# Delta layer: level products of batch pairs, decay sums and block stores placed earlier, 12 block transfers a turn issued by ScalarE

## What was changed

In the level products two batches (b even and odd) share a PSUM bank: the result of one goes to partitions 0 to 63, that of the other to 64 to 127, and their matmuls alternate. The second product of the first level takes both batches of a pair in one matmul of 128 rows and 128 columns against a block-diagonal `U_second`. At the last level, matmuls use 64 rows instead of 128. TensorE's order becomes: projections 0 to 2, first product of level 0, projection 3, second product, level 1, decay sums of the next turn (into banks 0 to 3), first product of level 2, the norms' matmuls, second product. VectorE does the conv taps of tile 1 between the two halves of level 0. ScalarE exponentiates the decays before `solve`, issues the 8 loads of `U` between the conv tiles 1 and 2, and 4 of the 8 stores of blocks before the root of the output norm. `U_second` is loaded by 8 transfers instead of 4. The last coefficients `Im` of chunk 1 are computed after the blocks are announced.

```diff
         def unit(b, h, c):
-            return b * UC + h * 2 + c
+            return (b % 2 * (B // 2) + b // 2) * UC + h * 2 + c
+        def side(b):
+            return slice(b % 2 * (P // 2), (b % 2 + 1) * (P // 2))
...
+        def store_blocks(engine, of):
+            for r in of:
+                at = slice(r * INNER, (r + 1) * INNER)
+                engine.dma_start(blocks_in[r, :, 0].rearrange("u j i -> j u i"), Bm[at, :, at]).then_inc(blk_stored, 16)
...
# SyncE, move_blocks
-                sp.wait_ge(bi_ready, t * B + B)
-                for r in range(BLK):
-                    at = slice(r * INNER, (r + 1) * INNER)
-                    sp.dma_start(blocks_in[r, :, 0].rearrange("u j i -> j u i"), Bm[at, :, at]).then_inc(blk_stored, 16)
+                sp.wait_ge(bm_ready, t * B + B)
+                store_blocks(sp, range(0, BLK, 2))
...
                 for r in range(1, BLK, 2):
-                    sp.dma_start(U_second[half(r), :, half(r)], blocks_out[r, :, 0].rearrange("u j i -> j u i"))\
-                        .then_inc(u_loaded, 16)
-                sp.wait_ge(u_zero, t + 1)
-                for r in range(BLK):
-                    at = slice(r * INNER, (r + 1) * INNER)
-                    sp.dma_start(U[at, :, at], blocks_out[r, :, 0].rearrange("u j i -> j u i")).then_inc(u_loaded, 16)
+                    for w in range(2):
+                        at = slice(w * (P // 2) + half(r).start, w * (P // 2) + half(r).stop)
+                        sp.dma_start(U_second[at, :, :, at].rearrange("p v i n -> p (v i) n"),
+                                     blocks_out[r, w * (NU // 2):(w + 1) * (NU // 2), 0].rearrange("u j i -> j u i"))\
+                            .then_inc(second_loaded, 16)
...
# TensorE
+            def sum_decays(t, q):
+                pe.wait_ge(raw_done, t * 4 + 4)
+                pe.wait_ge(cur_ready, t + 1)
+                for b in range(B):
+                    pe.matmul(ps[:, b, :], id_bf, neg_bf.unsqueeze(1).to_broadcast([P, UC, P]), start=True, stop=False)
...
+                    done.then_inc(decay_sum, 1)
...
+            def times_first(t, n):
...
+                for pair in range(B // 2):
...
+                    for i in range(UC):
+                        for b in (2 * pair, 2 * pair + 1):
+                            u = unit(b, 0, 0) + i
+                            if n < LV - 1:
+                                done = pe.matmul(half_tile(2 * pair, i)[side(b)], B_second[n][:, u, :], UTs[n][:, u, :],
+                                                 start=True, stop=True)
+                            else:
+                                done = pe.matmul(half_tile(2 * pair, i)[side(b + 1)], Bm[top, u, low], UTs[n][top, u, :],
+                                                 start=True, stop=True)
                     done.then_inc(x_ready, 1)
...
+            def times_second(t, n):
...
+                for pair in range(B // 2):
+                    pe.wait_ge(xs_ready, at + (pair + 1 if n == 0 else 2 * pair + 2))
...
                     for i in range(UC):
                         if n == 0:
+                            done = pe.matmul(bank(2 * pair + 1).rearrange("p (w u n) -> p w u n", w=2, u=UC)[:, :, i, :],
+                                             Xs[n][:, pair, i, :], U_second[:, pair, i, :], start=True, stop=True)
+                            continue
...
             def turn(t, q, more):
                 if more:
                     pe.wait_ge(w_loaded, t * 16 + 32)
-                    for ct in range(4):
+                    for ct in range(3):
...
                         project(t + 1, ct)
-                level(t, 0)
-                level(t, 1)
+                times_first(t, 0)
+                if more:
+                    project(t + 1, 3)
+                times_second(t, 0)
+                times_first(t, 1)
+                times_second(t, 1)
+                if more:
+                    sum_decays(t + 1, 1 - q)
+                times_first(t, 2)
                 if more:
                     norms(t + 1)
-                level(t, 2)
+                times_second(t, 2)
                 solve(t, q, more)
...
# ScalarE
+            def store_half(t):
+                act.wait_ge(bm_ready, t * B + B)
+                store_blocks(act, range(1, BLK, 2))
+            def load_u(t):
+                act.wait_ge(inv_stored, t * 16 + 16)
+                act.wait_ge(u_zero, t + 1)
+                for r in range(BLK):
+                    at = slice(r * INNER, (r + 1) * INNER)
+                    act.dma_start(U[at, :, at], blocks_out[r, :, 0].rearrange("u j i -> j u i")).then_inc(u_loaded, 16)
...
                 if more:
                     act.wait_ge(conv_cur_ready, n + 1)
-                    for ct in range(3):
-                        tap(n, ct)
+                    tap(n, 0)
+                    tap(n, 1)
+                load_u(t)
+                if more:
+                    tap(n, 2)
                     silu(n, o, 0)
...
                 extend_u(t)
+                if more:
+                    decays(n, o)
                 solve(t, q)
                 if more:
-                    decays(n, o)
+                    take_cross(n)
                     root_k(n)
                 squares(t, 0, *range(EARLY, B))
                 squares(t, 1, *range(B))
+                if more:
+                    store_half(n)
                 root_out(t)
...
# VectorE
                     taps(n, 0)
+                take_x(t, 0)
+                if more:
                     taps(n, 1)
-                for m in range(LV):
-                    level(t, m)
+                take_y(t, 0)
+                for m in range(1, LV):
+                    take_x(t, m)
+                    take_y(t, m)
                 solve(t, q, more)
```

More of the change, by code:

```diff
@@ L43, in constants @@
     c[:, C_NEG:C_NEG + P] = np.where(col < row, -1e30, 0.0)
-    c[:, C_MT:C_MT + P // 2] = row // OUTER[0] == np.arange(P // 2) // OUTER[0]
+    c[:, C_MT:C_MT + P // 2] = row % (P // 2) // OUTER[0] == np.arange(P // 2) // OUTER[0]
     c[:, C_BD:C_BD + P] = row // LIN_DH == col // LIN_DH
@@ L235, in delta_layer @@
         U, UTs = sb("U", [P, NU, P]), [sb(f"UT{s}", [P, NU, P // 2]) for s in OUTER]
-        U_second = sb("U_second", [P // 2, NU, P // 2])
-        Xs = [sb("Xs0", [P // 2, NU, P])] + [sb(f"Xs{s}", [P, NU, P // 2]) for s in OUTER[1:]]
+        U_second = sb("U_second", [P, B // 2, UC, P])
+        Xs = [sb("Xs0", [P, B // 2, UC, P])] + [sb(f"Xs{s}", [P, NU, P // 2]) for s in OUTER[1:]]
         vn0, vn0s, rhs1, out_x = (sb(n, [P, B, GQA, P]) for n in ("vn0", "vn0s", "rhs1", "out_x"))
@@ L276, in delta_layer @@
             sem(n) for n in ("ss_ready", "sse_ready", "c_ready", "rk_ready", "z_ready", "z_done", "vt_ready", "v_ready"))
-        decay_sum, decay_ready, kk0_ready, cross_ready, bi0_ready, kk1_ready, bi_ready = (
-            sem(n) for n in ("decay_sum", "decay_ready", "kk0_ready", "cross_ready", "bi0_ready", "kk1_ready", "bi_ready"))
+        decay_sum, decay_ready, kk0_ready, cross_ready, bi0_ready, kk1_ready, bm_ready = (
+            sem(n) for n in ("decay_sum", "decay_ready", "kk0_ready", "cross_ready", "bi0_ready", "kk1_ready", "bm_ready"))
         blk_stored, inv_stored, ut_loaded = sem("blk_stored"), sem("inv_stored"), sem("ut_loaded")
-        blk_loaded, blk_done, u_zero, u_loaded, ut_done = (
-            sem(n) for n in ("blk_loaded", "blk_done", "u_zero", "u_loaded", "ut_done"))
-        packed, x_ready, xs_ready, y_ready, u_ready = (sem(n) for n in ("packed", "x_ready", "xs_ready", "y_ready", "u_ready"))
+        blk_loaded, blk_done, u_zero, u_loaded, second_loaded, ut_done = (
+            sem(n) for n in ("blk_loaded", "blk_done", "u_zero", "u_loaded", "second_loaded", "ut_done"))
+        packed, x_ready, xs_ready, y_ready, u_ready, x_seen = (
+            sem(n) for n in ("packed", "x_ready", "xs_ready", "y_ready", "u_ready", "x_seen"))
         w0_ready, vn0_ready, vn0s_ready, r1_ready, rhs1_ready, w1_ready = (
@@ L321, in half_tile @@
             return ps[:, 4 + b, i * (P // 2):(i + 1) * (P // 2)]
+        def side(b):
+            return slice(b % 2 * (P // 2), (b % 2 + 1) * (P // 2))
+        XS_OF_TURN, XS_BEFORE = 2 + 2 * B, (0, 2, 2 + B)
         ab = ps[:, 4, :].rearrange("p (t n) -> p t n", t=NT)
@@ L442, in norms @@
                 pe.wait_ge(sq_added, t + 1)
-                pe.wait_ge(raw_done, t * 4 + 3)
+                pe.wait_ge(decay_ready, t * B + 1)
                 assert C_LT == C_UT + P
@@ L455, in project_z @@
                         pe.wait_ge(wz_loaded, t * 16 + 16)
-                        pe.wait_ge(raw_done, t * 4 + 4)
+                        pe.wait_ge(decay_ready, t * B + B)
                         if not peeled:
@@ L476, in turn_v @@
                     done.then_inc(vt_ready, 1)
+            def sum_decays(t, q):
[3 more added lines that the diff above has]
```

(148 more changed lines are left out.)

14 lines of the change are left out of this document (1 added, 13 removed).

## The program it belongs to

```python
mixed_qkv = silu(causal_depthwise_conv1d(x @ W_qkv))     # 4 taps
diff = g[..., :, None] - g[..., None, :]                 # g: cumulative log decay of the chunk
decay_mask = exp(diff * tril) * tril
attn = -(einsum('bhcid,bhcjd->bhcij', k_beta, key) * decay_mask)   # strictly lower part
# rows 1..127: a[i] += a[i] @ a, then + I; this is (I - attn)^-1
value_corrected = attn @ v_beta
k_cumdecay = attn @ (k_beta * exp(g)[..., None])
# two chunks in order: v_new, chunk_out, state
out = rmsnorm_gated(core, z, norm_w) @ W_out
```

## Baseline

| what | before |
|---|---|
| median of 3 runs | 1983.1 us (1980.85 to 1987.96) |
| profiled execution, its own time | 1977.17 us |
| its span in the profile | 1975.4 us |
| mean granted clock of TensorE | 0.953 |
| TensorE matmuls busy | 1821.7 us, 92% |
| VectorE busy | 1281.8 us, 65% |
| ScalarE busy | 1005.3 us, 51% |
| one turn of the delta layer (622.3 to 693.3 us): TensorE busy | 70.2 of 71.0 us |

### Profiler output for the unedited kernel

The page is one execution under the profiler, slowest core; times in us unless marked ns, Lnnn a source line. Parts: engine busy times, 40 slices in busy tenths (PEclk is TensorE's granted clock), DMA queues, the critical chain, the costliest instruction groups (busy, mean ns, idle before and its releaser), DMA issues. The chain is left out here.

```text
span 1975.4 us, 29575 instructions
## 1 busy us (share of the span) xinstructions
PE 1821.7 (92%) x9996; PEld 1330.3 (67%) x9996; DVE 1281.8 (65%) x3321; ACT 1005.3 (51%) x2341; POOL 147.1 (7%) x124
## 2 busy tenths in 40 slices
PE   6899999999999999999999754899998899999897
PEld 4678768777876877787687752555555656776654
DVE  5778788788878788888888758322223634454535
ACT  5667776676677667667766431211112244444421
POOL 1011011101101110110111000000000000000000
PEclk8999999999999999999999877899999999999999
DMA  2101110110111011011101100122331000000010
GB/s 88 33 13 29 38 38 7 34 39 16 26 36 40 6 33 40 14 28 38 38 7 22 22 32 0 55 80 79 91 93 59 27 27 27 14 13 13 17 42 29
DMA packets 134866, 68.43 MB, mean 35 GB/s; under 512 B 108720, under 2 KB 117424, under 8 KB 134448
## 3 DMA queue, kind: packets, MB, share of 16 engines
q1 hardware_dynamic: 134704, 66.45, 13.1%
HBM read 59.01 MB, written 7.41 MB: 34 GB/s over the span
## 5 line engine op out<-in xcount | busy, mean ns | idle before, releaser
L436 PE MATMUL ps<-xT,w_in 128*128 128x512 f32 x512 | 227.3, 602 | 13.3 <-DMA w_in<-in_w_in 7.1
L436 PEld LDWEIGHTS ps<-xT,w_in 128*128 128x128 f32 x512 | 97.8, 193 | 133.3 <-issue 124.4
L1379 PE MATMUL ps<-xT,m_w 128*128 128x512 f32 x400 | 181.9, 598 | 0.7 <-PEq L107 0.7
L918 DVE SCALAR_TENSOR_TENSOR conv<-raw,conv_cur,conv 128x1020 f32<-128x1020 f32 (+2 forms) x96 | 121.2, 1276 | 44.0 <-ACT conv L695 41.7
L1416 ACT ACTIVATE m_sg<-ps 128x512 f32<-128x512 f32 x50 | 29.9, 597 | 221.1 <-PE ps L1379 221.1
L1459 DVE TENSOR_TENSOR m_mid<-ps,m_weight 128x512 f32<-128x512 f32 x44 | 30.5, 692 | 165.4 <-PE ps L1379 165.4
L918 DVE SCALAR_TENSOR_TENSOR vT<-raw,conv_cur,vT 128x1020 f32<-128x1020 f32 (+2 forms) x96 | 135.2, 1409 | 2.3
L1379 PEld LDWEIGHTS ps<-xT,m_w 128*128 128x128 f32 x400 | 76.6, 192 | 76.5 <-issue 74.0
L462 PE MATMUL ps<-w_z,xT 128*128 128x256 f32 x512 | 126.2, 379 | 0.0
L590 PE MATMUL ps<-w_out,E 128*128 128x256 f32 x512 | 116.9, 382 | 0.0
L462 PEld LDWEIGHTS ps<-w_z,xT 128*128 128x128 f32 x512 | 96.0, 190 | 19.5 <-issue 7.7
(11 more groups left out here) (291 smaller groups left out, 4005.8 us busy)
## 6 DMA issues: line engine op xcount, KB each, us to landing
m_w<-in_m_w SPq DMA_DIRECT2D x25, 384.0 KB, 3.4
w_in<-in_w_in SPq DMA_DIRECT2D x16, 512.0 KB, 4.6
m_weight<-m_comb_rows SPq DMA_DIRECT2D x20, 256.0 KB, 4.3
x_w<-in_x_w SPq DMA_DIRECT2D x8, 640.0 KB, 3.9
w_z<-in_w_in SPq DMA_DIRECT2D x16, 256.0 KB, 3.1
w_out<-in_w_out SPq DMA_DIRECT2D x16, 256.0 KB, 2.9
d_blocks_out<-blk_uu SPq DMA_DIRECT2D x16, 256.0 KB, 3.0
f_raw<-in_f_w SPq DMA_DIRECT2D x8, 384.0 KB, 3.0
```

The lines of the kernel that those rows point to most:

```text
L436: done = pe.matmul(ps[:, 2 * (ct % 2) + h, :], w_in[:, c, ct * P:(ct + 1) * P], k.xT[:, c, h * 512:(h + 1) * 512], start=c == 0, stop=c == ...
L918: ins = dve.scalar_tensor_tensor(to, src, conv_cur[:, w:w + 1], to, ALU.mult, ALU.add)
L1379: done = pe.matmul(ps[:, 4 + 2 * half + m, :], w_gu[q][:, m, c, :], k.xT[:, c, half * HALF:(half + 1) * HALF], start=c == 0, stop=c == KT - 1)
```

## Timing with the edit

The edit cost 3.4% of the run time.

The kernel became slower: 2049.9 us (median of 4 runs, 2033.9 to 2057.3) against 1982.0 us, a ratio of 1.034 (95% interval 1.026 to 1.041). The profiled execution spans 2055.6 us against 1975.4 us.

What follows compares the result with a forecast made beforehand. TensorE was taken to bound the delta layer (busy 70.2 of a turn's 71.0 us), VectorE after the solve. A turn changes by -4 to -0.3 us, likeliest -1.3 us; over 16 turns -21 us, giving 1962 us, range 1918 to 2004 us.

Steps and rivals of the forecast that it cites:

- TensorE's level work shrinks by about 7 us a turn: Delta layer's levels: half as many, fuller matmuls, overlapping in opposite column halves, take about 7 us a turn off TensorE.
- Little of it is saved, because ScalarE and VectorE stand close behind: Levels: other chains stand close behind TensorE; ScalarE waits only 2.00 us for it before extending U at level 1.
- Moving the decay sums saves some 1 us after the solve: After the solve VectorE is the bound, so moving the 2.6 us of decay sums saves some 1 us a turn.
- If ScalarE is held as long as SyncE was, the solve starts 0.5 us later: Before conv tile 2: eight loads hold ScalarE 4.91 us, about 2.5 us remains, and the solve starts 0.5 us later.
- 2.00 us of ScalarE's slack at level 1: ScalarE's wait for TensorE before extending U at level 1, 2.00 us, set against about 2.5 us of remaining hold.
- issuing that is free: ScalarE's loads of U: if issuing is nearly free, the solve starts about 3 us earlier and a turn changes by -4 us.
- Its ends: Change of a whole turn: between -4 us (issuing free) and -0.3 us (issuing holds ScalarE), -1.3 us likeliest.
- its way to the other side: ScalarE held 4.91 us, TensorE at 1.2 GHz into the solve: +1.7 us a turn, 2010 us; slower by over 0.3%: 0.28.
- A turn was taken as 71.0 us: Delta layer before the change: one turn takes 71.0 us, with TensorE busy for 70.2 us of it.

## Afterwards

### Why the prediction was wrong

It gave 1962 us (1918 to 2004) and faster; measured were 2049.9 us, 3.4% slower.

**TensorE's level work shrinks by about 7 us a turn: right.** Over the 15 turns that have projections, the matmuls of the three levels were busy for 15.1 us a turn before and 9.8 us after, and for 8.4 us where the clock was held up. The second product of level 0 went from 4.51 to 1.95 us, 32 first-product matmuls from 2.08 to 1.15 us. TensorE's busy time fell by 25 us in all even though many of its matmuls now ran at half clock.

**Little of it is saved, because ScalarE and VectorE stand close behind: right, and it was still too hopeful.** With the two main costs taken away (eight loads by SyncE, clock held up by throw-away matmuls) the kernel took 1985.8 us, 1.002 of before. So the paired products and the moved decay sums together brought nothing here. The decay sums' 2.6 us of TensorE now stand ahead of the solve, and the traces show the levels paced by a chain of TensorE, VectorE and ScalarE; that this chain alone sets their length was read from the waits and not tested.

**Moving the decay sums saves some 1 us after the solve: wrong.** That stretch went from 16.9 to 17.0 us. It was right that VectorE sets its pace: cutting 2.0 us of VectorE's conv taps there shortened it to 15.3 us. VectorE's coefficients became 0.3 us shorter (7.8 to 7.5 us). But the prediction put the four stores of blocks, which ScalarE also issues now, at nothing: issuing them holds ScalarE for 1.88 us, until 0.55 us after VectorE has the input of the output norm's root ready, and VectorE's wait for that root grew from 0.28 to 0.79 us in each of these turns. No run gave the stores back, so this is read from the traces alone.

**If ScalarE is held as long as SyncE was, the solve starts 0.5 us later: the first step that failed.** The hold was as named, 4.92 us, of which 4.03 us were idle time, about 2.8 us more than before in the same turn. But the solve started 2.9 us later in the turn. Giving the eight loads back to SyncE took 1.7 us of that away and brought the kernel from 2049.9 to 2020.9 us; on the old order the same loads issued by ScalarE cost 1.1 us a turn. The term that was wrong is the one taken off: the prediction let 2.00 us of ScalarE's slack at level 1 swallow most of a delay of 2.5 us. Over the 15 turns that slack was 0.86 us in the mean, up to 2.1 us where the clock had been low and nothing in three of the turns where it had not. With the mean, the same sum gives an estimate of 1.6 us, close to the 1.7 us measured. The prediction also split its weight between issuing that holds ScalarE and issuing that is free, although eight such transfers were seen to take 4.91 us on SyncE. Its ends do not quite add up either: 0.5 us lost and some 1 us saved make -0.5 us, not -0.3 us.

**The solve itself was taken as unchanged: the second step that failed, a term missing from the sum.** It grew from 8.9 to 10.9 us, because TensorE's clock was granted at 0.50 when it began or soon after, in 14 of 15 turns. The prediction had this as its way to the other side, but priced it at 1.7 us a turn with the hold included; the turn grew by 5.0 us. With throw-away matmuls in TensorE's waits and wider matmuls for the norms, the clock stayed at 1.00, the solve took 8.9 us again, and the kernel fell from 2049.9 to 2007.2 us.

**The turn that the sum was made on was not a typical one.** A turn was taken as 71.0 us. From one first projection to the next this one takes 69.8 us (622.3 to 692.1 us), and the mean is 69.1 us. From the first projection to the solve it takes 32.2 us, where the mean is 30.9 us: the clock was at 0.50 in it for 7 us, as in only two others, and so both TensorE's old level work and ScalarE's wait for it were longer than in most.

The main cause of the measured outcome is thus two costs that the change brought in, on top of a gain of nothing: the lowered clock of TensorE (43 us come back when it is held up) and ScalarE held by issuing the eight loads (29 us come back when SyncE issues them). They overlap: both together bring back 64 of the 68 us, once the filler is cut to where it does not stand in the way. How the 5.6 us before the first full turn and the few in the last one divide was not tried.

### What to carry to other kernels

Work taken from the busiest engine counts only until the next chain is as long, so write down that chain for the stretch before counting the gain. Take a slack or a wait as its mean over many turns: the one turn read here had 2.00 us where the mean was 0.86 us. A transfer issued by a compute engine holds that engine for its issue time, so read that time from the row of the engine that issues it now, and look for what must run right behind it. Small transfers are not cheap in this: in the trace before, the instruction that issues one of 16 KB takes 0.45 us, one of 512 KB 0.55 us (medians). Where TensorE changes from busy to waiting, look at the granted clock of the stretch behind it, as half speed may reach work that was not touched.

### What the runs showed of the hardware

Adding work made the kernel faster: 30 throw-away matmuls a turn and 32 times as many moving columns in the norms' matmuls gave 43 us back; the granted clock, 1.00 where it had been 0.50 for a part of each turn, is the only thing found that explains it. The norms' 16 matmul instructions took 2.00 us with 64 moving columns against 1.95 us with two before the change. The clock also fell in stretches in which TensorE was busy all the time: in the kernel before within the 4.40 us from 638.20 us, all of them busy, with a mean clock of 0.83, and in the changed kernel within the 2.20 us from 702.50 us, all of them busy, with 0.81. And eight transfers of 16 KB take the same 4.9 us to issue on ScalarE as on SyncE.
